# Attention pass of a graph network: the softmax chain of the next batch started inside the current one, and a share of the message products given to ScalarE

**Profiler page.** The page is one execution under the profiler, slowest core; times in us unless marked ns, Lnnn a source line. Parts: engine busy times, 40 slices in busy tenths (PEclk is TensorE's granted clock), DMA queues, the critical chain, the costliest instruction groups (busy, mean ns, idle before and its releaser), DMA issues. The chain is left out here.

```text
span 11023.6 us, 158440 instructions
## 1 busy us (share of the span) xinstructions
PE 6908.6 (63%) x38250; PEld 5149.8 (47%) x38251; DVE 5418.0 (49%) x13204; ACT 2028.0 (18%) x4970; POOL 4114.3 (37%) x3788
## 2 busy tenths in 40 slices
PE   8744444437987777774846666666488334444598
PEld 4333333423655555552724444444367324444466
DVE  4443333334237777774146666666511673444433
ACT  6522222211211111111211111111222000000133
POOL 0048888820015555541123444434110106666200
PEclk9867667767987777776976777766699556666699
DMA  4268988831335555551424444444232432222100
GB/s 137 68 145 166 168 166 165 162 81 32 153 131 157 155 157 156 155 129 42 121 91 128 136 132 132 134 129 129 73 102 95 140 113 85 86 84 84 47 12 17
DMA packets 642138, 1266.80 MB, mean 115 GB/s; under 512 B 111675, under 2 KB 405564, under 8 KB 630788
## 3 DMA queue, kind: packets, MB, share of 16 engines
q0 software_dynamic: 316112, 743.57, 27.9%
q1 hardware_dynamic: 325684, 520.10, 15.2%
HBM read 1013.38 MB, written 249.87 MB: 115 GB/s over the span
## 5 line engine op out<-in xcount | busy, mean ns | idle before, releaser
L1927 POOL DMA_INDIRECT rows<-l_kv,index_staged x1728 | 1707.1, 988 | 2445.1 <-DVE messages L2191 1500.5
L1046 POOL DMA_INDIRECT gcn_sums<-out,target x806 | 1311.7, 1627 | 299.3 <-issue 149.3
L2018 PE MATMUL sum<-messages,hot 128*128 128x260 f32 (+1 forms) x3456 | 1128.1, 468 | 224.3 <-DVE sums L2135 121.1
L864 POOL DMA_INDIRECT rows<-l_h,index_staged x806 | 765.4, 950 | 942.9 <-ACT index_staged L850 470.3
L1997 PE MATMUL q<-queries,spread 128*128 x5184 | 1044.7, 393 | 52.5 <-DVE spread L2102 39.9
L885 PE MATMUL sums<-hot,rows 128*128 128x128 f32 x3224 | 571.6, 345 | 684.6 <-issue 253.2
L1064 PE MATMUL g<-same,hot 128*128 128x128 f32 x1612 | 328.1, 394 | 904.0 <-DVEq L1113 625.2
L2018 PEld LDWEIGHTS sum<-messages,hot 128*128 128x128 f32 x3456 | 715.2, 224 | 364.2 <-DVE sums L2135 133.1
L885 PEld LDWEIGHTS sums<-hot,rows 128*128 128x128 f32 x3224 | 528.6, 254 | 727.7 <-issue 299.9
L1997 PEld LDWEIGHTS q<-queries,spread 128*128 128x128 bf16 x5184 | 709.4, 140 | 335.7 <-issue 60.9
L1064 PEld LDWEIGHTS g<-same,hot 128*128 128x128 f32 x1612 | 315.7, 304 | 928.6 <-issue 928.6
(11 more groups left out here) (454 smaller groups left out, 12430.4 us busy)
## 6 DMA issues: line engine op xcount, KB each, us to landing
window<-gcn_rows SPq DMA_DIRECT2D x806, 128.0 KB
rel<-slot_rel SPq DMA_DIRECT2D x216, 256.0 KB
l_kv<-stage SPq DMA_DIRECT2D x26, 2048.0 KB
src_row<-in_src_row SPq DMA_DIRECT2D x62, 832.0 KB
first_part<-in_L_ffn_first SPq DMA_DIRECT2D x32, 1030.0 KB
rows<-l_kv,index_staged POOLq DMA_INDIRECT x1728
edge_attr<-in_attr SPq DMA_DIRECT2D x124, 208.0 KB
lanes<-src_lane_row SPq DMA_DIRECT2D x62, 416.0 KB
```

Of the source, the lines that this page charges most:

```text
L864: pool.indirect_dma_start(out=rows[:, u, j, :], out_offset=None, in_=table, in_offset=bass.IndirectOffsetOnAxis(ap=staged[:, u, j:j + 1], ...
L1046: pool.indirect_dma_start(out=copies[m], out_offset=bass.IndirectOffsetOnAxis(ap=target[:, u, j:j + 1], axis=0), in_=out[:, u, j, :], in_o ...
L1927: pool.indirect_dma_start(out=rows[:, u, j, :], out_offset=None, in_=table, in_offset=bass.IndirectOffsetOnAxis(ap=staged[:, u, j:j + 1], ...
L2018: ins = pe.matmul(sum_ps[g % 2][:, 0:W], hot[:, u, j, :], messages[:, u, j, :, :].rearrange("p h d -> p (h d)"), start=r == 0, stop=r == R ...
```

**Starting point.**

- median of 3 runs: 11052.3 us (11048.84 to 11060.99)
- profiled execution: 11025.19 us, span 11023.6 us
- busy, share of the span: PE, DVE, ACT, POOL: 63%, 49%, 18%, 37%
- a stretch of 100 us in the first pass (3500 to 3600 us): PE, DVE, ACT, POOL busy; granted TensorE clock: 74.41, 76.55, 15.21, 53.25 us; 0.75
- the same in the second pass (7000 to 7100 us): 66.83, 64.38, 11.80, 39.14 us; 0.70
- DVE L2191 `messages` (weigh), 128x1024, x432: 507.5 us, 1216 ns each
- ACT L1945 `hot`, 128x512, x432: 258.0 us, 597 ns each

**Reference program.**

```python
# layer 1 (4 heads of 64), relation-typed tables k and msg
score = jnp.sum(aw_q_edge * k[row_idx], axis=-1) * (relation_pri[etype] / SQRT_DK)
m = jax.ops.segment_max(score, col_idx, num_segments=n)
ex = jnp.exp(score - m[col_idx])
denom = jax.ops.segment_sum(ex, col_idx, num_segments=n)
agg = jax.ops.segment_sum((ex / denom[col_idx])[..., None] * msg_edge, col_idx, num_segments=n)
# layer 2 (8 heads of 32): the same, and the score has a bias per edge and head
score = jnp.einsum('ehd,ehd->eh', Q[dst], K[src]) / np.sqrt(HD)
score = score + jax.nn.relu(efeat @ W1 + b1) @ W2 + b2
```

**Change tried.** VectorE's stream of a batch is put in another order. A batch now begins with the joining of its chunks, whose scores were reduced and scanned in the batch before; `reduce` and `scan_chunks` of the next batch follow behind `raise_tops` and `rescale`. The first two sums of a batch are added at its own end, the other two in the next. The queries have 3 PSUM banks and not 4, and the bank of the small products is split in two (`early`, `late`). TensorE's stream follows: queries are issued one group at a time between the steps of the chain. On ScalarE, the copies of the one-hot matrix and of the ends belong to the next batch, and behind them ScalarE makes the products of the last chunks of the batch, 16 instructions (4 chunks of 4 heads in the first pass, 2 of 8 in the second); VectorE's `weigh` covers the other chunks. The second half of a batch's gathers waits for ScalarE's products. The counter of dependent VectorE steps is split in two (`chained`, `linked`).

```diff
-    TURN = 6
+    TURN, QUERY_BANKS = 6, 3
+    BY_ACT = 16 // H
+    PIECE = (B - BY_ACT) // 2
...
 # gpsimd, gather
-                        pool.wait_ge(weighted, b * 2 + (h + 1))
+                        if h == 0:
+                            pool.wait_ge(weighted, b * 2 + 2)
+                        else:
+                            pool.wait_ge(scaled, b + 1)
...
 # scalar, batch
+                    after = later(t, 1)
+                    act.wait_ge(joined, b + 1)
+                    act.activation(ends[0:1, 0, :, 0], merged[0:1, 0, :, B], ACT.Copy).then_inc(ends_out, 1)
                     act.wait_ge(joins_full, b + 1)
                     act.activation(joined_in[:, :], joins_ps, ACT.Copy).then_inc(joins_out, 1)
...
                     act.activation(messages[:, u, :, :, HD], below[:, :, :], ACT.Exp).then_inc(exp_out, 1)
+                    if left:
+                        keep_hot(after, 0)
+                        keep_ends(after)
+                        keep_hot(after, 1)
+                    act.wait_ge(exp_out, b + 1)
+                    for j in range(B - BY_ACT, B):
+                        for h in range(H):
+                            ins = act.activation(messages[:, u, j, h, 0:HD], rows[:, t[1] % 3, j, D + h * HD:D + (h + 1) * HD],
+                                                 ACT.Copy, scale=messages[:, u, j, h, HD:HD + 1])
+                    ins.then_inc(scaled, 1)
...
 # tensor, add_up: the groups that hold ScalarE's chunks wait for them
-                    if g % 2 == 0:
-                        pe.wait_ge(weighted, b * 2 + (g // 2 + 7))
+                    last_chunk = g * RUN + RUN - 1
+                    if last_chunk < B - BY_ACT:
+                        pe.wait_ge(weighted, b * 2 + (7 + last_chunk // PIECE))
+                    else:
+                        pe.wait_ge(scaled, b + 4)
...
 # tensor, batch, behind the joins
                     if not first:
-                        add_up(before, 3)
+                        add_up(before, 2)
...
+                    if left and bias is not None:
+                        turn_bias(after)
+                    if left > 1:
+                        queries(second, 0)
                     pe.wait_ge(topped, b + 3)
                     pe.sem_inc(turning, 1)
                     pe.transpose(top_ps, top[:, :], k.ident[0:R, 0:R]).then_inc(top_full, 1)
+                    if not first:
+                        add_up(before, 3)
                     if left > 1:
-                        for g in range(GROUPS):
-                            queries(later(t, 2), g)
+                        queries(second, 1)
+                    if left:
+                        turn_hot(after, 0)
+                        turn_scores(after)
+                    if left > 1:
+                        queries(second, 2)
+                    if left:
+                        turn_ends(after)
+                        turn_hot(after, 1)
+                    add_up(t, 0)
+                    add_up(t, 1)
+                    if left > 1:
+                        queries(second, 3)
...
 # vector, weigh
-                        at = slice(h * HALF_B, (h + 1) * HALF_B)
+                        at = slice(h * PIECE, (h + 1) * PIECE)
...
 # vector, batch
-                    reduce(t)
-                    if not first:
-                        add(before, 0)
-                    scan_chunks(t)
-                    if left:
-                        multiply(after, 0)
-                        multiply(after, 1)
                     join_chunks(t)
-                    if not first:
-                        add(before, 1)
                     if left:
                         multiply(after, 2)
+                        multiply(after, 3)
                     raise_tops(t)
                     if left:
-                        multiply(after, 3)
-                    if left > 1:
-                        spread_out(later(t, 2))
+                        reduce(after)
+                    lower(t)
                     if not first:
                         add(before, 2)
-                    lower(t)
-                    if not first:
                         add(before, 3)
                     rescale(t)
+                    if left:
+                        scan_chunks(after)
                     weigh(t)
+                    if left > 1:
+                        multiply(second, 0)
+                        multiply(second, 1)
+                    if left > 2:
+                        spread_out(later(t, 3))
+                    add(t, 0)
+                    add(t, 1)
```

More of the change, by code:

```diff
@@ L1840, in attention_pass @@
         one, less = ph.sb("one", [1, 1]), ph.sb("less", [1, H])
-        q_ps = [ph.ps(f"q{n}", [P, RUN, D]) for n in range(GROUPS)]
+        q_ps = [ph.ps(f"q{n}", [P, RUN, D]) for n in range(QUERY_BANKS)]
         hot_ps = ph.ps("hot_ps", [P, HALF_B, P])
         sum_ps = [ph.ps(f"sum{n}", [P, 512]) for n in range(2)]
-        bank = ph.ps("small", [P, 512])
-        s_ps, bias_ps, top_ps = bank[0:R, 0:P], bank[:, P:P + R], bank[:, P + 64:P + 64 + R]
-        ends_ps, joins_ps, change_ps = bank[0:1, 2 * P:2 * P + 2 * R], bank[0:R, 3 * P:3 * P + 2], bank[:, 3 * P + 8:3 * P + 8 + H]
+        early, late = ph.ps("early", [P, 512]), ph.ps("late", [P, 512])
+        s_ps, bias_ps, ends_ps = early[0:R, 0:P], early[:, P:P + R], early[0:1, 2 * P:2 * P + 2 * R]
+        top_ps, joins_ps, change_ps = late[:, 0:R], late[0:R, P:P + 2], late[:, 2 * P:2 * P + H]
         index_staged, gathering = ph.sem("index_staged"), ph.sem("gathering")
@@ L1857, in attention_pass @@
             ph.sem(n) for n in ("share_in", "share_out", "change_full", "lowered", "exp_out"))
-        weighted, summed, added, rescaled, chained = (
-            ph.sem(n) for n in ("weighted", "summed", "added", "rescaled", "chained"))
+        weighted, summed, added, rescaled, chained, linked = (
+            ph.sem(n) for n in ("weighted", "summed", "added", "rescaled", "chained", "linked"))
+        scaled = ph.sem("scaled")
         cleared, turning, loading = ph.sem("cleared"), ph.sem("turning"), ph.sem("loading")
@@ L1946, in keep_hot, with keep_ends @@
                                    ).then_inc(hot_out, 1)
[L1948 to L1951, removed]
-                    if not first:
-                        act.wait_ge(joined, b)
-                        act.activation(ends[0:1, 0, :, 0], merged[0:1, 0, :, B], ACT.Copy).then_inc(ends_out, 1)
+                def keep_ends(t):
+                    b = number(t)
                     act.wait_ge(ends_full, b + 1)
@@ L1958, in batch @@
                     act.activation(ends[0:1, 1, :, 1:], firsts[:, :, ::-1], ACT.Copy).then_inc(ends_out, 1)
+                def batch(t, first, left):
+                    b, u = number(t), t[1] % 2
+                    after = later(t, 1)
+                    act.wait_ge(joined, b + 1)
+                    act.activation(ends[0:1, 0, :, 0], merged[0:1, 0, :, B], ACT.Copy).then_inc(ends_out, 1)
                     act.wait_ge(joins_full, b + 1)
@@ L1974, in _ @@
                     stage((0, u))
+                keep_hot((0, 0), 0)
+                keep_ends((0, 0))
+                keep_hot((0, 0), 1)
                 batches(act, batch)
@@ L1996, in queries @@
                         for m in range(3):
-                            ins = pe.matmul(q_ps[g][:, r, :], spread[:, u, g * RUN + r, :], qs[:, bass.ds(tile, 1), m, :],
+                            ins = pe.matmul(q_ps[(t[1] * GROUPS + g) % QUERY_BANKS][:, r, :], spread[:, u, g * RUN + r, :], qs[:, bass.ds(tile, 1), m, :],
                                             start=m == 0, stop=m == 2)
@@ L2025, in turn_bias, with turn_scores, turn_ends @@
                     pe.wait_ge(bias_in[u], pair_turns(t, 16 * B))
-                    pe.wait_ge(rescaled, b)
                     pe.sem_inc(turning, 1)
                     pe.transpose(bias_ps, bias_rows[:, u, :], k.ident[0:R, 0:R]).then_inc(bias_full, 1)
-                def batch(t, first, left):
-                    b, u = number(t), t[1] % 2
-                    before = later(t, -1)
-                    if not first:
[L2034 to L2037, removed]
-                    pe.sem_inc(turning, 1)
-                    pe.transpose(s_ps, sc[:, u, :, :].rearrange("p j h -> p (j h)"), k.ident[:, :]).then_inc(s_full, 1)
-                    turn_hot(t, 1)
-                    if not first:
-                        add_up(before, 2)
-                    pe.wait_ge(scanned, b + 1)
+                def turn_scores(t):
+                    pe.wait_ge(scored, number(t) + 1)
+                    pe.sem_inc(turning, 1)
+                    pe.transpose(s_ps, sc[:, t[1] % 2, :, :].rearrange("p j h -> p (j h)"), k.ident[:, :]).then_inc(s_full, 1)
+                def turn_ends(t):
+                    pe.wait_ge(scanned, number(t) + 1)
                     pe.sem_inc(turning, 1)
@@ L2046, in batch @@
```

(93 more changed lines are left out.)

**After the run.** The edit cost 3.6% of the run time.

The changed kernel takes 11463.86 us (median of 8 runs, 11450.51 to 11470.2), beside 11064.09 us for the kernel before on the same chips: a ratio of 1.0361, 95% interval 1.035 to 1.0372. It is slower by some 400 us, where 570 us less had been predicted. The profiled span grew from 11023.6 to 11451.0 us.

What follows compares the result with a forecast made beforehand. VectorE, with TensorE close behind, was to bound the first pass and the load queue the second; savings of 250 and 340 us, together 590, were cut to 570, giving 10,480 us, 10,260 to 10,800 eight times in ten.

Steps and rivals of the forecast that it cites:

- Most waits close: VectorE's chain: `reduce` covers the turning of the maximum; scaling, products and adds cover scan to join, so most waits close.
- A batch of 13.0 us in the first pass and 15.8 in the second: Whole batch: from 15.28 and 18.94 us down to these, saving 250 us in the first pass and 340 in the second.
- The 2.5 us set down for them: VectorE, first-pass batch: small gaps at dependent adds and register loads, added to 10.5 us busy.
- the 1.5 us wait: VectorE, first pass: longest wait of the chain, 1.54 us in front of `below_max` for the turned maximum.
- way to slower: ScalarE's 16 pieces at 0.5 us each delay sums, gathers and join: 1 us more per batch, 11,270 us; slower 0.09.
- ScalarE's products: ScalarE, behind the end copies: 16 pieces of some 0.23 us each, 3.7 us per batch.
- The load queue as a floor of 14.7 us in the second pass: Second pass: bias rows and other loads need 14.7 us per batch, where VectorE would allow 14.
- The weighing taken from VectorE: VectorE to ScalarE: half the weighing in the first pass (1.2 of 2.35 us), a quarter in the second (0.6 us).

**Why the prediction was wrong.**

The main cause of the loss: the new order puts hand-offs that VectorE waits for next, TensorE's turned scores above all, behind query groups into the time in which GpSimd's row gathers are at work, and there TensorE's semaphore increments (its signals that a step is done) reach the waiting engines microseconds late. The number that shows it is the pair without gathers. With the gathers left out from the fourth batch of each pass on, the changed kernel took 10341.37 us and the kernel before 10557.79, so the order and the split are worth 216 us; with them, the changed kernel took 11463.86 and the kernel before 11064.09. The trace bears out the way: in the changed kernel's first pass the increment of the turned scores came 7.45 us (median) behind the matmul's recorded end, and with the gathers left out every increment of TensorE in the two passes came within 0.02 us, in either order.

- **"Most waits close."** This step failed: the prediction had counted on the work placed between a hand-off and its use to cover the wait. It took a hand-off to cost what it costs in the stretch read from the old trace, wherever it is put. In the changed kernel VectorE waited 669.5 us in front of its scan of the turned scores, where it had waited 80.7, and 628.0 in front of adding the sums, where it had waited 293.4. In one batch TensorE turned the scores by 3518.20 us and the increment came at 3525.64. With the gathers left out the scan waited 59.4 us in all: the cover would have been enough.
- **A batch of 13.0 us in the first pass and 15.8 in the second.** It measured 18.74 and 19.59 us, and 13.61 and 14.37 with the gathers left out. VectorE's busy time was as counted, 10.5 us per batch of the first pass (782.42 us of 1400), and the count of the order by itself was near; the gaps were the wrong term. The 2.5 us set down for them measured some 8.3. The sum had no term for the gathers, which cost the changed kernel 5.1 and 5.2 us per batch and the kernel before 0.7 and 3.6. The old order lost little in the first pass: its hand-offs inside the gathers' time went through, and the one at their end, the turned maximum, was the 1.5 us wait that the prediction read as plain latency. Its increment came 1.1 us (median) behind the recorded end, and 0.01 us with the gathers left out.
- **The time of the gathers was left out.** The prediction speaks of it only in its way to slower. ScalarE's copy of their indices stayed at the end of its batch, so the 16 products given to ScalarE pushed it back by some 4 us, and GpSimd waited 2472.5 us for it in all. The rows are needed only batches later, and VectorE waited just 17.0 us for them; what counts is what the gathers run beside. With the copy ahead of the products and nothing else changed, the kernel took 11214.43 us, a ratio of 1.0136 to the kernel before in place of 1.0361.
- **ScalarE's products.** Their size was right: 16 took 3.92 us in the first pass, with 3.7 predicted. The way to slower named in the prediction was products of 0.5 us each, which would make the second half of the gathers late; that the time went to the slower side doesn't bear it out. The gathers came late by the place of their index copy, not by the length of a product. With the products taken out and the order kept, the kernel was still slower than the one before, 11241.82 us, a ratio of 1.0153.
- **The load queue as a floor of 14.7 us in the second pass.** The prediction took the time of SyncE's loads as fixed. The 8 bias loads of a batch took 10.84 us in the stretch read, beside gathers, and 7.68 us (median) without gathers in either order: the gathers had stretched the loads as well, and without them a batch of the changed kernel takes 14.37 us.
- **The weighing taken from VectorE** came as predicted, 507.5 to 329.3 us. That is 178 us, against 635 us more of waiting at the four hand-offs.

The first explanation after the result was wrong as well: that the gathers must meet SyncE's mask loads to make the increments late. With the masks moved away and `rel` issued a batch ahead, a batch of the first pass still took 17.26 us, and with all of SyncE's loads left out 17.27. Beside the gathers the loads add about 1.5 us to a batch of the first pass and 1.1 to one of the second.

What stays open: what holds TensorE's increments, whether GpSimd's work or the rows' packets bring it about, and why not from the first gather on. The traces point to the query groups (each a register load and 6 matmuls). Counted over the first pass, from the first gather of a burst to the end of the last, 412 of 742 recorded increments that lay behind a query group of the same burst, or were its own, came over 1 us late in the changed kernel, and 6 of 111 without such a group ahead of them. The old order runs most of its queries outside the bursts, and 76 of 688 increments with no query group ahead of them were late; with its gathers started some 6 us later, beside the queries, 677 of 892 behind a query group were late and 0 of 194 ahead of one. But increments late in a burst are also those with a query group ahead of them, and no run leaves the queries out, so it isn't shown that they are the condition. Some increments in the bursts have no record at all, so a part of the recording in the lateness isn't ruled out either.

**What to carry to other kernels.**

A hand-off between engines had no fixed price here: before placing a dependent step, look at what the gathers are doing at that time, at what the handing engine has issued since they began, and at how late such hand-offs were where the old trace had both together. When work is put into an engine's stream, look at what stands behind it there, even if that feeds something needed only batches later; here a 0.2 us copy of indices set the start of 10 us of gathers. And where a reordering loses, run old and new with the suspected neighbour left out: the pair tells in one step whether the order or the company is at fault.

**What the runs showed of the hardware.**

While a burst of 8 gathers (each 0.95 us on GpSimd, 1.25 us apart) is at work, TensorE's increments came up to 8 us after the recorded (modelled) end of the matmul, several of them then within 0.2 us. Without gathers none in the two passes came more than 0.02 us after it. In the same stretches plain register steps of SyncE's stream took about 0.7 us each, 216 of 1090 in the changed kernel's first pass, where they otherwise took 0.04; without gathers none took over 0.3. ScalarE's and VectorE's increments, where they are on record, mostly came 0.01 us after the end; in the bursts many are missing, so that they are never late isn't shown. The Trainium skill's page "SBUF — State Buffer", in "SBUF: two separate sides", says that a DMA and a compute operation can't slow each other and that TensorE never waits on anyone there. The runs show TensorE's hand-offs slowed with the gathers at work and prompt without them (669.5 us and 59.4 us of waiting in front of the scan), so for this kernel's hand-offs the measurement decides; it does not say that the SBUF ports are the place.

Sixteen ScalarE products of 128x64 with a scale from SBUF took 3.92 us in a row, 0.245 us each, though a single record lasts 0.326 us (median over both passes): their records overlap.
